# Masks made in pairs, eight table buffers, and one node tile with a rest mask in the attention stage of a graph and expert layer

## The edit

- Masks of two neighbouring tiles are made by one VectorE AND over 128 x 1024 words; relus, comparisons and masks lie in paired tiles, and there are 14 mask buffers for 12. The tiles compared on VectorE are 2, 3, 7, 10, 11 for 2, 5, 8, 11, 14.
- Tables have eight buffers for four. The room comes from hid, whose sums now go back into seq, with the denominators in den; wout_hi and headsT_lo lie elsewhere.
- Tile 13 has no adjacency products. VectorE makes a second mask for it, mask XOR adjacency, and TensorE multiplies mask and rest mask each with the 66 columns that belong to it.
- Row s1 of head 0 is spread by TensorE (a matrix with a first row of ones) and copied out by ScalarE in four parts, for the DMA from DRAM.
- At the start TensorE runs eight idle products (keep_awake) before the transposes of W_seq, tile 0's adjacency is scaled before VectorE waits for the score weights, and tile 0's node products stand before the transposes of tile 1. The idle products ahead of the heads are 10 for 26.

```diff
-DVE_TILES = (2, 5, 8, 11, 14)
+DVE_TILES = (2, 3, 7, 10, 11)
+APART = 13
...
-    NT, NM, NB = 11, 12, 4
-    assert len(ACT_TILES) == NT
+    NT, NM, NB = 10, 14, 8
+    assert len(ACT_TILES) == NT + 1 and NM % 2 == 0
...
-        relus = [after(f"relu{k}", [P, N], F8) for k in range(NT)]
-        above = after("above", [P, N], U8)
-        hid = at(start_of["above"] + 3072, "hid", [P, T, H, DC], F32)
+        relus = [after(f"relu{k}", [P, 2, N], F8) for k in range(NT // 2)]
+        W_BASE = SIZE - 2 * WC * 2 * FC * D * 4
+        assert cursor[0] <= W_BASE
+        seq = at(W_BASE, "seq", [P, T, D], F32)
+        den = after("den", [P, T, H], F32)
         tables = after("tables", [P, NB, T, 2 * VC], F16)
         both = after("both", [P, T, VC], F32)
-        seq = after("seq", [P, T, D], F32)
+        above = after("above", [P, 2, N], U8)
+        mixed = after("mixed", [P, 2, N], U8)
         a_row = [after(f"a_row{k}", [P, N], F32) for k in range(2)]
         a_row_end = cursor[0]
-        masks = [at(SIZE - (NM - k) * N, f"mask{k}", [P, N], U8) for k in range(NM)]
+        masks = [at(SIZE - (NM - 2 * k) * N, f"mask{k}", [P, 2, N], U8) for k in range(NM // 2)]
...
-        wout_hi = at(start_of["w1_3_hi"], "wout_hi", [P, DK, D], F32R)
-        headsT_lo = [at(start_of["w1_2_hi"], "headsT_lo0", [P, DK, P], F32R), after("headsT_lo1", [P, DK, P], F32R)]
-        assert start_of["seq"] <= start_of["wout_hi"] and cursor[0] <= start_of["a_row1"]
+        wout_hi = at(start_of["w2_2_hi"], "wout_hi", [P, DK, D], F32R)
+        headsT_lo = [at(start_of["w2_3_hi"], "headsT_lo0", [P, DK, P], F32R), after("headsT_lo1", [P, DK, P], F32R)]
+        assert start_of["tables"] <= start_of["wout_hi"] and cursor[0] <= start_of["tables"] + (NB - 1) * T * 2 * VC * 2
...
+        def signs_of(j):
+
+            pair = [i in ACT_TILES for i in (j & ~1, j | 1)]
+            if all(pair):
+                return relus[[i for i in range(0, T, 2) if i in ACT_TILES and i + 1 in ACT_TILES].index(j & ~1)]
+            return mixed if any(pair) else above
...
-            load_a(0, 0)
...
+            def keep_row(g):
+                act.wait_ge(row_spread, g + 1)
+                act.activation(a_row[0][:, g * 512:(g + 1) * 512], ps[:, g, :], ACT.Copy).then_inc(first_row_in, 1)
+            keep_row(0)
...
             act.wait_ge(args_ready, 1)
             act.activation(sumB[2][:], sumB[0][:], ACT.Exp).then_inc(exps_ready, 1)
             act.activation(sumB[3][:], sumB[0][:], ACT.Exp, scale=ALPHA).then_inc(exps_ready, 1)
+            keep_row(1)
             act.wait_ge(args_ready, 2)
             act.activation(ratio[:], sumB[4][:], ACT.Exp, scale=ALPHA - 1.0).then_inc(exps_ready, 1)
+            keep_row(2)
+            keep_row(3)
...
             def head(h):
                 k = h % 2
-                act.wait_ge(a_row_in[k], (h // 2 + 1) * 16)
+                if h > 0:
+                    act.wait_ge(a_row_in[k], (h // 2 + k) * 16)
+                else:
+                    act.wait_ge(first_row_in, 4)
                 for n, j in enumerate(ACT_TILES):
-                    if h > 0:
-                        act.wait_ge(mask_ready, (h - 1) * T + j + 1)
-                    act.activation(relus[n][:], a_row[k][:], ACT.Relu, scale=STEEP, bias=steep_b[:, h, j:j + 1],
+                    if h > 0 and j == APART:
+                        act.wait_ge(mask_used, (h - 1) * T + APART + 1)
+                    elif h > 0:
+                        act.wait_ge(mask_ready, (h - 1) * T + (j | 1) + 1)
+                    act.activation(signs_of(j)[:, j % 2, :].bitcast(F8), a_row[k][:], ACT.Relu, scale=STEEP, bias=steep_b[:, h, j:j + 1],
                                    saturate=False).then_inc(relu_ready, 1)
...
+            def link(t, k):
+                dve.wait_ge(deg_ready, t + 1)
+                steps.done(dve.tensor_scalar(lonely[:, k:k + 1], deg[:, k:k + 1], 0.0, None, ALU.is_equal))
+                dve.tensor_scalar(adj_b[k][:], adj_b[k][:], lonely[:, k:k + 1], LINK, ALU.add, ALU.mult).then_inc(adjb_ready, 1)
...
+                        link(0, 0)
                         dve.wait_ge(score_weights, 1)
...
-                dve.tensor_tensor(hid[:, :, h, :], b4[:, :, 0, :], b4[:, :, 1, :], ALU.add).then_inc(head_done, 1)
+                dve.tensor_tensor(seq[:, :, h * DH:(h + 1) * DH], b4[:, :, 0, 0:DH], b4[:, :, 1, 0:DH], ALU.add)
+                dve.tensor_tensor(den[:, :, h], b4[:, :, 0, DH], b4[:, :, 1, DH], ALU.add).then_inc(head_done, 1)
...
-                def compare(d):
-                    j = DVE_TILES[d]
-                    wait(dve, mask_ready, h * T + DVE_TILES[d - 1] + 1 if d else (h - 1) * T + DVE_TILES[-1] + 1)
-                    dve.tensor_scalar(above[:], a_row[k][:], neg_b[:, h, j:j + 1], EDGE, ALU.is_gt, ALU.mult).then_inc(above_ready, 1)
-
-                dve.wait_ge(a_row_in[k], (h // 2 + 1) * 16)
-                r = d = 0
-                for j in range(T):
-                    wait(dve, mask_used, h * T + j + 1 - NM)
-                    if j in DVE_TILES:
-                        dve.wait_ge(above_ready, h * len(DVE_TILES) + d + 1)
-                        source, d = above, d + 1
-                    else:
-                        dve.wait_ge(relu_ready, h * len(ACT_TILES) + r + 1)
-                        source, r = relus[r], r + 1
-                    dve.tensor_tensor(masks[(h * T + j) % NM][:].bitcast(I32), source[:].bitcast(I32), adjT[:, j, :].bitcast(I32),
-                                      ALU.bitwise_and).then_inc(mask_ready, 1)
-                    if j == 5 and h > 0:
-                        combine(h - 1)
-                    if j == 7 and h > 0:
-                        weigh(h - 1)
-                    if j == 0 or j - 1 in DVE_TILES and d < len(DVE_TILES):
-                        compare(d)
-                    if h == 0 and j == 3:
-                        values(1)
-                        split(1)
-                    if j == 9 and h + 2 < H:
-                        values(h + 2)
-                    if j == 12 and h + 2 < H:
-                        split(h + 2)
+                def compare(j):
+                    last_use = {2: 11 - T, 3: 11 - T, 7: 7 - T, 10: 3, 11: 3}[j]
+                    wait(dve, mask_ready, h * T + last_use + 1)
+                    dve.tensor_scalar(signs_of(j)[:, j % 2, :].bitcast(U8), a_row[k][:], neg_b[:, h, j:j + 1], EDGE, ALU.is_gt,
+                                      ALU.mult).then_inc(above_ready, 1)
+
+                def mask_pair(j):
+                    pair = (j, j + 1)
+                    wait(dve, mask_used, h * T + j + 2 - NM)
+                    by_dve = sum(i <= j + 1 for i in DVE_TILES)
+                    if any(i in DVE_TILES for i in pair):
+                        dve.wait_ge(above_ready, h * len(DVE_TILES) + by_dve)
+                    if any(i in ACT_TILES for i in pair):
+                        dve.wait_ge(relu_ready, h * len(ACT_TILES) + j + 2 - by_dve)
+                    dve.tensor_tensor(masks[(h * T + j) % NM // 2][:].bitcast(I32), signs_of(j)[:].bitcast(I32),
+                                      adjT[:, j:j + 2, :].bitcast(I32), ALU.bitwise_and).then_inc(mask_ready, 2)
+
+                if h > 0:
+                    dve.wait_ge(a_row_in[k], (h // 2 + k) * 16)
+                else:
+                    dve.wait_ge(first_row_in, 4)
+                compare(2)
+                compare(3)
+                mask_pair(0)
+                mask_pair(2)
+                if h == 0:
+                    values(1)
+                    split(1)
+                compare(7)
+                mask_pair(4)
+                if h > 0:
+                    combine(h - 1)
+                mask_pair(6)
+                if h > 0:
+                    weigh(h - 1)
+                compare(10)
+                compare(11)
+                mask_pair(8)
+                if h + 2 < H:
+                    values(h + 2)
+                mask_pair(10)
+                mask_pair(12)
+                dve.wait_ge(mask_ready, h * T + APART + 1)
+                dve.tensor_tensor(signs_of(APART)[:, APART % 2, :].bitcast(I32), masks[(h * T + APART) % NM // 2][:, APART % 2, :].bitcast(I32),
+                                  adjT[:, APART, :].bitcast(I32), ALU.bitwise_xor).then_inc(rest_ready, 1)
+                if h + 2 < H:
+                    split(h + 2)
+                mask_pair(14)
...
+            keep_awake(0, 8)
             for b in range(DK):
...
+            def prepare(t, k):
+                q = 1 - k
+                if isinstance(t, int) and t == 2:
+                    node_products(t, k)
+                turn_tile(t, q)
+                if live(t, 2, T) and not (isinstance(t, int) and t == 2):
+                    node_products(t, k)
             in_pairs(pe, T, 4, T + 3, prepare)
...
+            def spread_row(g):
+                pe.wait_ge(s1T_ready, g + 1)
```

(102 more changed lines are left out.)

## The program it belongs to

```python
xn = layernorm(x)
seq = (xn @ W_seq).reshape(N, H, DH)                    # N 2048, H 16, DH 32
s1 = einsum('nhd,d->hn', seq, a1); s2 = einsum('nhd,d->hn', seq, a2)
scores = leaky_relu(s1[:, :, None] + s2[:, None, :], 0.2)
scores = scores + (1 - adj)[None] * -65500.0            # adj is 0 or 1, 2048 x 2048
hidden = einsum('hij,jhd->ihd', softmax(scores), seq).reshape(N, 512)
x = x + elu(hidden @ W_out + b_out)
x = x + experts(layernorm(x))                           # 8 experts, 512 -> 2048 -> 512, capacity 256
```

## Baseline

| what | value |
| --- | --- |
| time, median of three | 944.71 us |
| profiled execution, its own time and span | 949.65 us and 947.9 us |
| TensorE (PE), weight load, VectorE (DVE), ScalarE (ACT), GpSimd busy | 914.8, 842.7, 750.3, 715.8, 41.7 us |
| node products L1115 on the chain of waits | 27% of the span |
| relu L584 on the chain | 15% |
| mask products L1205 on the chain | 14% |
| adjacency products L1190 and L1196 on the chain | 4% and 3% |

### Profiler output for the unedited kernel

The page is one execution under the profiler, slowest core; times in us unless marked ns, Lnnn a source line. Parts: engine busy times, 40 slices in busy tenths (PEclk is TensorE's granted clock), DMA queues, the critical chain, the costliest instruction groups (busy, mean ns, idle before and its releaser), DMA issues.

```text
span 947.9 us, 23375 instructions
## 1 busy us (share of the span) xinstructions
PE 914.8 (97%) x9948; PEld 842.7 (89%) x9948; DVE 750.3 (79%) x1085; ACT 715.8 (76%) x723; POOL 41.7 (4%) x55
## 2 busy tenths in 40 slices
PE   6999799999999999999989999999999999999997
PEld 5999799999999999999978888888888888888885
DVE  4997799999999999998878858858576676767570
ACT  4896799999999999999858775756566574748470
POOL 0001000000000000000000260000000000000000
PEclk9999999999999999999999999999999999999999
DMA  7782811111111111112074147565757565657500
GB/s 277 282 294 79 273 48 46 47 47 47 46 47 47 46 47 47 47 47 102 2 302 188 76 180 267 178 222 178 231 187 242 183 220 177 226 184 243 179 31 14
DMA packets 54331, 133.30 MB, mean 141 GB/s; under 512 B 4018, under 2 KB 4018, under 8 KB 50144
## 3 DMA queue, kind: packets, MB, share of 16 engines
q1 hardware_dynamic: 51296, 124.22, 37.7%
q0 software_dynamic: 2560, 7.75, 2.1%
q10 hardware_dynamic: 384, 0.00, 0.0%
HBM read 115.66 MB, written 16.97 MB: 140 GB/s over the span
## 4 chain that ended last, share of the span: by engine, by line
PE 72%; ACT 16%; DVE 4%; issue 3%; DMA 2%; POOL 1%; SPq 0%; POOLq 0%; ACTq 0%; DVEq 0%
PE ps L1115 27%; ACT relu L584 15%; PE ps L1205 14%; PE ps L1339 12%; PE ps L1341 6%; PE ps L1190 4%; PE ps L1196 3%; PE ps L1110 2%; PE ps L1150 1%; POOL slots_dram L497 1%; PE ps L1132 1%; DMA wseq_sb<-in_L_gnn_W_seq_dram 1%; DVE both L825 1%; PE ps L1262 1%; ACT both L576 1%
## 5 line engine op out<-in xcount | busy, mean ns | idle before, releaser
L1205 PE MATMUL ps<-tables,mask 128*128 128x132 f16 x4096 | 354.6, 223 | 9.0 <-DVE mask L877 4.7
L584 ACT ACTIVATE relu<-a_row,steep_b 128x2048 fp8e4<-128x2048 f32 x176 | 334.8, 1991 | 5.9 <-DMA a_row<-s1T_dram 5.9
L1205 PEld LDWEIGHTS ps<-tables,mask 128*128 128x128 fp8e4 x4096 | 314.9, 98 | 11.0 <-issue 5.5
L1190 PE MATMUL ps<-tables,adjT 128*128 128x132 f16 x1536 | 180.6, 223 | 0.1
L1339 PE MATMUL ps<-xT,w_hi 128*128 128x512 f32 x512 | 180.2, 394 | 0.0
L1049 DVE TENSOR_TENSOR w_lo<-w_raw,w_hi 128x2048 fp32r<-128x2048 f32 x64 | 144.6, 2290 | 40.6 <-ACT w_hi L631 35.0
L1190 PEld LDWEIGHTS ps<-tables,adjT 128*128 128x128 fp8e4 x1536 | 145.5, 98 | 0.3 <-issue 0.3
L1341 PE MATMUL ps<-xT,w_lo 128*128 128x256 f32 x512 | 144.7, 283 | 0.0
L877 DVE TENSOR_TENSOR mask<-relu,adjT 128x512 int32<-128x512 int32 x176 | 119.3, 684 | 6.6 <-ACT relu L584 6.6
L631 ACT ACTIVATE w_hi<-w_raw 128x2048 fp32r<-128x2048 f32 x64 | 119.4, 1906 | 0.0
L1339 PEld LDWEIGHTS ps<-xT,w_hi 128*128 128x128 f32 x512 | 96.2, 188 | 22.2
(11 more groups left out here) (173 smaller groups left out, 1272.5 us busy)
## 6 DMA issues: line engine op xcount, KB each, us to landing
w_raw<-in_L_ffn_w_dram SPq DMA_DIRECT2D x64, 1024.0 KB, 5.4
adj_in<-in_adj_dram SPq DMA_DIRECT2D x16, 1024.0 KB, 5.0
a_row<-s1T_dram SPq DMA_DIRECT2D x16, 1024.0 KB, 4.7
slots_dram<-slot_init SPq DMA_DIRECT2D x1, 4128.0 KB, 20.3
slot_rows<-slots_dram SPq DMA_DIRECT2D x16, 258.0 KB, 2.8
x_in<-in_x_dram SPq DMA_DIRECT2D x16, 256.0 KB, 5.1
rows<-in_x_dram SPq DMA_DIRECT2D x4, 1024.0 KB, 9.2
out_dram<-rows SPq DMA_DIRECT2D x16, 256.0 KB
```

Source lines behind the costliest of these rows:

```text
L584: act.activation(relus[n][:], a_row[k][:], ACT.Relu, scale=STEEP, bias=steep_b[:, h, j:j + 1], saturate=False).then_inc(relu_ready, 1)
L1190: ins = pe.matmul(node_ps[:, n, DC:7 * DC].rearrange("p (k b c) -> p k b c", k=2, b=3)[:, :, 0:3:2, :], adjT[:, j, cols].bitcast(F8), tabl ...
L1205: return pe.matmul(node_ps[:, n, at0:at0 + 2 * VC], masks[(h * T + j) % NM][:, cols].bitcast(F8), tables[:, h % NB, j, :], start=first, st ...
```

## Forecast, written ahead of the run

The prediction took TensorE to close the ring in the heads, with ScalarE's floor about 1 us a head below. It summed 944.7 - 7 (heads) - 3 (first row) - 4.5 (start) to about 930 us and predicted 931, range 922 to 940.

## On the chip

The kernel now needs 0.61% less time.

The changed kernel takes 939.4 us, median of five (937.9 to 940.08), beside 944.95 us for the kernel before: a ratio of 0.9939, 95% interval 0.9927 to 0.995, so 4.7 to 6.9 us faster. The forecast was 931 us. The profiled execution of before (949.65 us) was 4.7 us above its median, so the two spans, 947.9 and 937.5 us, differ by more than the kernels do.

A forecast was written before the change was run, and what follows sets the result against it.

The forecast's parts named there:

- 7 us for the heads: Heads: tile 13's lost shared columns were taken to save 0.45 us a head, 7 us in all.
- a last line of 931: Whole kernel: predicted 931 us, range 922 to 940; chances 0.88 faster, 0.04 within 0.2%, 0.08 slower.
- the three terms of the sum: Whole kernel: savings of 7 us in the heads, 3 us from the first row and 4.5 us at the start.
- Three engines nearly level, ScalarE's floor 1 us under TensorE's head: Heads: TensorE closes the ring every 23 us; ScalarE needs some 22.0 us, allowing no more than 1 us gain a head.
- 0.48 us a head from tile 13: Heads, TensorE: tile 13 loses 66 shared columns of 198, a third of a sixteenth of some 23 us.
- Pairs leave VectorE level: Heads, VectorE: pairing saves the start of eight ANDs and pays it back with the XOR.
- Eight tables give nothing: Heads 3 and 11: adjacency products merge, but the same columns flow, so no gain was counted.
- 3 us from the first row: Before the heads: ScalarE's 5.93 us DRAM wait shortens by 3 us, as VectorE's tables and two comparisons still come first.
- 4.5 us from the start (idle products that raise TensorE's rate, 3.5, and the new order, 1): Start: faster transposes and score products (6.97 us) save about 3.5 us, reordering 1 us; node products move with TensorE.
- The slower side: Heads: XOR and coarser pair hand-over make VectorE slowest, 1 us more a head, 953 us; slower had chance 0.08.
- The expert stage is untouched: Expert stage: the change was taken to leave it as it was, with no term in the sum.

## Looking back

### Why the gain was 5.6 us and not 14

The main cause of the measured gain, and of its size: the rest mask (the second mask that replaces one tile's adjacency products) saves TensorE about 0.40 us a head, but TensorE's saved time counts in only one head of two. Two heads together became 0.40 us shorter (45.86 to 45.46 us), not 0.80; with the rest mask alone taken back the kernel lost 2.3 us and its heads were 3.25 us longer, where the forecast had 7 us for the heads. About as much is missing at the start: with the old start put back the kernel lost 0.7 us, where the forecast had 4.5. That 939.4 us (for a sum of 930.2 and a last line of 931) still lies within the forecast range of 922 to 940 us is luck: none of the three terms of the sum had its size.

- *Three engines nearly level, ScalarE's floor 1 us under TensorE's head.* Right that ScalarE waits for TensorE, wrong to take the 1.42 us of one head for each head: in the next it is 0.60 us. In one stretch TensorE's odd head closes the ring (23.15 us, then 22.75), in the next ScalarE's relus or VectorE's work do (22.71, then 22.72). With 0.95 us of TensorE's work left out of each even head, two heads took 45.46 to 45.53 us wherever the clock stayed up; with 0.79 us left out of each odd head they took 45.13.
- *0.48 us a head from tile 13.* About right as work (tile 13 trades its adjacency products and eight wide mask products a half for sixteen narrow ones): in the half of the target tiles that had adjacency products, the sixteen small products take 0.51 us where the sixteen full ones of the tile beside it take 0.94, and in the other half 0.50 us where eight full ones take 0.47: 0.40 us saved. The trace has 57.5 ns for a product of 132 columns (32 products in 1.84 us) and 31 ns for one of 66. By the formula for the isolated gap at the full clock in the Trainium skill (TensorE: Matmul & The Clock Gate, "Back-to-back issue gap"), N / 2.4 + 2.5 ns, an estimate is 57.5 ns for 132 columns and 30 ns for 66. The trace agrees with that formula, though its products each have a weight load, for which the same section of the Trainium skill has about 81 ns at 128 columns; there the measurement decides. The step that failed is taking 0.45 us a head for all sixteen.
- *Pairs leave VectorE level.* Right: over two heads VectorE was busy 43.43 us before, 42.49 with the rest mask taken back and 43.70 after.
- *Eight tables give nothing.* Too low: with the rest mask taken back heads 1 to 15 took 320.81 us for 321.64. The distances of all heads but 3 and 11, whose adjacency products are now merged, were within 0.02 us of those before; these two fell by 0.4 us each (23.44 to 23.04 and 23.74 to 23.34). No run put the four tables back alone.
- *3 us from the first row.* Too large: with the row from DRAM again the kernel lost 1.6 us. The forecast read a wait of 5.93 us from one trace; in two other executions with the DMA it was 4.24 and 4.39 us, and VectorE's tables filled the time up to the comparisons in any case. By the traces only 0.26 us of the gain is left behind head 0; the other 1.4 us come from shorter first pairs of heads, which the forecast did not have.
- *4.5 us from the start (idle products that raise TensorE's rate, 3.5, and the new order, 1).* This fell: with the old start put back the kernel took 940.26 us, 0.7 us more and within the spread. The 6.97 us of the score products were one execution's: the same start showed 4.09 us in another, and six executions with the idle products showed 3.86 to 5.26 us. The granted clock reads 1.00 over the 6.97 us, so why they were slow stays open. The order gave little in the trace: tile 0's products moved up into a stretch of low clock, 0.53 from 16 to 20 us and 0.62 from 20 to 24 us, near the lower of its two levels (with the old start put back 0.50 and 0.70), so that the first twelve came 0.227 us apart for 0.127, and the transposes of tile 1 now lie behind them. Products that began at 20.1 us for 25.1 left the next tile's only 1.4 us ahead (28.11 for 29.52), and with the old start put back these began at 27.07. The 27% of the chain that the page before gives to the helper line L1115 are mostly not node products: only about 49 of some 256 us lie in the first 100 us.
- *The slower side.* The XOR did not make VectorE the slowest engine by 1 us a head. Its work did become what closes the even stretch, 0.1 us behind ScalarE.
- *The expert stage is untouched.* Right: from the last evacuation to the end it took 468.5 us, and 468.1 us in the kernel before with the idle products alone.

By ratios, the start is worth 0.7 us, the row 1.6 and the rest mask 2.3 us; about 1 us is left for pairs, buffers and the spread between executions. Which of these smaller parts is more than zero stays open: only the rest mask's interval lies apart from the changed kernel's. Two single traces agree on where the gain lies: beside that of the kernel before with the idle products alone (span 941.9 us), the changed kernel's (937.5 us) is 1.0 us ahead where the relus go on behind head 0's evacuation and gains 4.1 us in heads 1 to 15.

### What to carry to other kernels

Before a saving on a busy engine is multiplied by the number of rounds, lay two or more rounds side by side: if the distances alternate, each stretch has its own closer, and a saving counts only in the stretch where the chain runs through that engine. A duration from the first microseconds of a program, such as the 6.97 us that were 4.09 us in another execution, needs more than one execution before it is used as a term. An earlier operand gains only what the next engine in line can use: look for what it is still doing at that moment, and follow the gain through the rounds behind it.

### What was not expected of the hardware

Leaving out work made the kernel slower. With 0.95 us less in each even head, TensorE waited 2.0 us at the start of every odd head from head 3 on, and in four of seven the granted clock was then 0.51 to 0.64 over the 4 us behind the wait (windows of 2 us), so between the two levels of 1.2 and 2.4 GHz and mostly at the lower; such a head took 25.27 to 25.63 us for 23.65 or 23.66. In the changed kernel the waits at the same place are 1.1 us at the most, and the clock stays at 1.00 there. Head 0 shows it too: a wait of 2.33 us for a mask is followed by a clock of 0.60 (112 to 116 us) in the changed kernel and one of 2.60 us by 0.63 (116 to 120 us) in the kernel before, yet with the row from DRAM one of 2.67 us by 1.00. So the wait alone does not decide it, and what else does was not tested. The Trainium skill (TensorE: Matmul & The Clock Gate, "HAM oscillation — how this bites in real kernels") tells of a kernel whose TensorE waits for a DMA before each group of products and starts each one throttled again; the trace agrees in kind for the wait of 2.0 us, though not in every head.
